# Attention heads turned three at a time and stacked by DMA, in a fused attention and expert layer

**Trace summary.** One profiled execution on the slowest core, in us unless ns is written; L12 is line 12 of the kernel. 1 busy time (PEld: TensorE's weight loads), 2 busy tenths in 40 slices (PEclk: granted clock), 3 DMA queues, 4 the chain that ended last, 5 costly groups with the idle time before them and its releaser, 6 DMA issues.

```text
span 888.8 us, 15746 instructions
## 1 busy us (share of the span) xinstructions
PE 712.6 (80%) x5254; PEld 576.9 (65%) x5254; DVE 646.9 (73%) x1566; ACT 468.6 (53%) x954; POOL 379.1 (43%) x347
## 2 busy tenths in 40 slices
PE   0447887887888888788878888888938999999994
PEld 0235766666666666676657677766726888888883
DVE  2467678777778878687787877885492867677797
ACT  0123436263664645556545465563515777777762
POOL 2265354476734639545144851443300000065673
PEclk9996779798999999999979999998978999999998
DMA  5120210203022021100000100000084487888752
GB/s 138 33 83 13 73 61 25 90 24 105 13 73 86 1 94 34 67 13 3 14 13 17 43 6 15 13 3 23 29 252 153 132 250 248 248 287 287 232 165 83
DMA packets 51623, 78.73 MB, mean 89 GB/s; under 512 B 6122, under 2 KB 31703, under 8 KB 51543
## 3 DMA queue, kind: packets, MB, share of 16 engines
q1 hardware_dynamic: 47447, 69.34, 24.5%
q0 software_dynamic: 4096, 8.40, 3.1%
HBM read 47.30 MB, written 29.88 MB: 87 GB/s over the span
## 4 chain that ended last, share of the span: by engine, by line
PE 47%; DVE 26%; POOL 10%; DMA 6%; issue 5%; ACT 4%; SPq 1%; DVEq 0%; ACTq 0%; POOLq 0%
PE bank L1520 10%; PE bank L1538 6%; DVE mx L1170 5%; DMA QK<-mT 5%; PE bank L1364 4%; PE bank L1542 3%; POOL stk_q L606 3%; PE bank L1292 3%; DVE xn L873 3%; POOL stk_k L606 2%; PE bank L1349 2%; PE bank L1367 2%; POOL expert_rows L648 2%; PE bank L1309 2%; PE bank L1365 2%
## 5 line engine op out<-in xcount | busy, mean ns | idle before, releaser
L687 ACT ACTIVATE prob<-bank 128x384 f32<-128x384 f32 x256 | 125.3, 491 | 171.2 <-PE bank L1295 170.4
L1170 DVE TENSOR_REDUCE mx<-bank 128x3 f32<-128x384 f32 x256 | 135.3, 553 | 41.2 <-PE bank L1367 39.8
L667 POOL DMA_INDIRECT QK<-expert_outs,out_at x64 | 66.1, 1032 | 177.3 <-PE bank L1520 147.4
L719 ACT ACTIVATE QK<-bank 120x512 fp32r<-120x512 f32 (+1 forms) x192 | 110.4, 600 | 37.0 <-PE bank L1349 36.3
L1364 PE MATMUL bank<-QK 120*128 120x256 f32 x256 | 105.1, 410 | 29.0 <-DVE mx L1170 27.9
L606 POOL TENSOR_TENSOR stk_q<-rot_q,stk_q 128x640 fp32r<-128x640 f32 x32 | 50.8, 1589 | 168.9 <-ACT stk_q L743 168.8
L1237 DVE TENSOR_TENSOR QK<-vaug,QK 128x512 fp32r<-128x512 f32 x124 | 86.1, 697 | 42.2 <-ACT QK L800 40.0
L1292 PE MATMUL bank<-QK 122*128 122x256 f32 x256 | 93.0, 363 | 16.8 <-DMA QK<-mT 16.8
L1364 PEld LDWEIGHTS bank<-QK 120*128 120x128 f32 x256 | 56.2, 219 | 43.5 <-DVE mx L1170 38.1
L648 POOL DMA_INDIRECT expert_rows<-xn,place_of x64 | 64.9, 1014 | 39.8 <-DVE place_of L1024 25.0
L1367 PE MATMUL bank<-mask_qk,identb 128*128 128x256 bf16 x256 | 80.0, 312 | 0.0
(11 more groups left out here) (230 smaller groups left out, 1729.1 us busy)
## 6 DMA issues: line engine op xcount, KB each, us to landing
wb<-weight_parts SPq DMA_DIRECT2D x46, 512.0 KB, 5.0
weight_parts<-wb SPq DMA_DIRECT2D x18, 512.0 KB
expert_outs<-prob SPq DMA_DIRECT2D x23, 256.0 KB, 4.6
xn<-in_L_ffn_W SPq DMA_DIRECT2D x16, 256.0 KB, 4.5
xn_parts<-xhl SPq DMA_DIRECT2D x16, 256.0 KB, 2.5
stk_q<-xn_parts SPq DMA_DIRECT2D x8, 512.0 KB, 4.8
expert_rows<-zeros SPq DMA_DIRECT2D x15, 256.0 KB, 3.6
rot_q<-expert_rows SPq DMA_DIRECT2D x12, 256.0 KB, 3.9
```

What stands on the lines that cost most here:

```text
L687: act_f(prob[:, h % P_SLOTS, :], ST_PS[h % 2][:, P:4 * P], ACT.Exp, scale=SCALE).then_inc(s_exp, 1)
L719: act_f(QK[0:rows, (par + 1) % 2, "qk".index(side), h0:h0 + 4, j * P:(j + 1) * P], B_PS[bank][0:rows, :].rearrange("p (h t) -> p h t", h=4 ...
L1170: V.tensor_reduce(mx[:, 0:3, h], ps[:, 0:3 * P].rearrange("p (a c) -> p a c", a=3), AX.X, ALU.max).then_inc(s_bfree[bank], 1)
```

**Old kernel.**

| what | value |
|---|---|
| median of 3 runs | 883.42 us (883.26 to 886.62) |
| profiled execution | 890.58 us, span 888.8 us |
| PE busy | 712.6 us (80%) |
| DVE busy | 646.9 us (73%) |
| ACT busy | 468.6 us (53%) |
| POOL busy | 379.1 us (43%) |
| attention stage, granted clock between 300 and 450 us | 0.95 |
| hardware DMA queue | 69.34 MB in 24.5% of 16 engines' span |

**Task.**

```python
xn = _layernorm(x, axis=-1)                      # x: 16 batches x 256 tokens x 128
# attention: 16 heads, content 8 + rope 32 = 40 columns
kv_c = x @ W_kv; kv_c = kv_c * rsqrt(mean(kv_c * kv_c) + EPS) * g_kv
q_c = x @ W_q
k = concat([heads(kv_c @ W_kdec), rope(heads(x @ W_krope))]); v = heads(kv_c @ W_vdec)
q = concat([heads(q_c @ W_qdec), rope(heads(q_c @ W_qrope))])
attn = softmax(where(causal, q @ k.T * scale, -inf)); out = (attn @ v) @ W_o
# experts: 8, the best two of each token, and a shared one (x is xn in both)
probs = softmax(x @ Wg); vals, idx = top_k(probs, 2); weights = vals / (sum(vals) + EPS)
y = silu(x @ W1 + b1) @ W2 + b2                  # 128 -> 512 -> 128, per expert
out = sum(weights * y[idx]) + 0.1 * (silu(x @ Ws1 + bs1) @ Ws2 + bs2)
x + attention(xn) + experts(xn)
```

**Patch.** The rotated heads are no longer stacked before they are turned. TensorE turns three heads (120 columns of the rotated tile) at a time; ScalarE evicts the high part from PSUM, VectorE subtracts it from the same PSUM bank for the low part. Heads are laid out so that group i of the three holds heads 0 to 5, 6 to 10 or 11 to 15, and eighteen DMAs per batch, each of 40 partitions and five or six heads, place the parts in the 120 rows of `QK` (3.9 MB per batch). GpSimd adds the two products of the rotation; its stacking is gone. Each step has one head of maxima, spread over two turns, and the maxima's transpose and DMA come in two halves. The weights' columns are reordered at the start in smaller copies. In the expert part the sums of gathered rows are spread over passes 17 to 30, the last chunks' among them, and a chunk's store follows earlier.

```diff
+HEADS_OF = (range(0, 6), range(6, 11), range(11, 16))
+TG = H // 3 + 1
+HP = 3 * TG
 STEPS = H
...
-UNITS_AT = {
...
-BY_DVE = (("t", 0, "q", 0), ("t", 0, "q", 4), ("t", 1, "k", 4), ("t", 1, "q", 4))
...
+SHIFT = 2
+MAX_AT = 6
+ORDERS = (("q", 0), ("q", 1), ("k", 0), ("k", 1))
+PROJ_AT = {4: 0, 7: 1, 10: 2, 13: 3}
+PIECE_AT = {5: (0, 0), 6: (0, 1), 8: (1, 0), 9: (1, 1), 11: (2, 0), 12: (2, 1), 14: (3, 0), 15: (3, 1)}
+ROPED_AT = {7: (2, 0), 10: (2, 1), 13: (2, 2), 0: (1, 3)}
+TURNED_AT = {8: (2, 0, 0), 9: (2, 0, 1), 11: (2, 1, 0), 12: (2, 1, 1), 14: (2, 2, 0), 15: (2, 2, 1),
+             1: (1, 3, 0), 2: (1, 3, 1)}
+MROWS_AT = {14: (1, 0), 6: (0, 1)}
...
+def units_at(s):
+    units = [(1, ("m", s - MAX_AT)) if s >= MAX_AT else (0, ("m", s - MAX_AT + H))]
+    if s in TURNED_AT:
+        ahead, order, half = TURNED_AT[s]
+        units.append((ahead, ("t", order, half)))
+    if s in MROWS_AT:
+        ahead, half = MROWS_AT[s]
+        units.append((ahead, ("n", half)))
+    return units
+UNIT_NO = {}
+for _b in range(-3, B + 1):
+    for _s in range(STEPS):
+        for _ahead, _what in units_at(_s):
+            if 0 <= _b + _ahead < B:
+                UNIT_NO[_b + _ahead, _what] = len(UNIT_NO)
...
-ADD_AT = {25: 0, 26: 1, 27: 2, 28: 3}
+ADD_AT = {17: ((0, 0),), 18: ((0, 1),), 19: ((1, 0),), 20: ((1, 1),), 21: ((2, 0),), 22: ((2, 1),), 23: ((3, 0),),
+          24: ((3, 1),), 25: ((4, 0), (4, 1)), 26: ((5, 0),), 27: ((5, 1),), 28: ((6, 0),), 29: ((6, 1),),
+          30: ((7, 0), (7, 1))}
+STORE_AT = {19: 0, 21: 1, 27: 2, 28: 3, 29: 4, 30: 5}
...
-        stk = {(s, j): sb(f"stk_{s}{j}", [P, H, KQ if s == "q" else KK], F32R)
-               for s in "qk" for j in range(NT)}
+        hs = sb("heads_high", [P, 2, TG, T], F32R)
+        ls = sb("heads_low", [P, 2, TG, T], F32R)
...
+            def place_max(beta, half):
+                sp.wait_ge(s_mT, 2 * beta + half + 1)
+                sp.dma_start(QK[KQ:KK, beta % 2, 0, half * GH:(half + 1) * GH, :].bitcast(F32),
+                             mT[:, half, :].bitcast(F32)).then_inc(s_mrow[half], 16)
+            def restack(beta, side, i):
+                n, heads = "qk".index(side), HEADS_OF[i]
+                if i == 0:
+                    k = UNIT_NO[beta, ("t", 2 * n + 1, 1)]
+                    sp.wait_ge(s_bfree[bank_of(k)], FREE_NO[k])
+                at_least(sp, s_st, (beta - 2) * H + heads[-1] + 1)
+                for row, part in enumerate((hs, hs, ls) if side == "q" else (hs, ls, hs)):
+                    sp.dma_start(QK[row * D:(row + 1) * D, beta % 2, n, heads[0]:heads[-1] + 1, :].bitcast(F32),
+                                 part[i * D:(i + 1) * D, n, 0:len(heads), :].bitcast(F32)).then_inc(s_rk[side][i], 16)
             def turn(b, par):
                 if known(b):
-                    sp.wait_ge(s_mT, b + 1)
-                    sp.dma_start(QK[KQ:KK, par, 0, :, :].bitcast(F32), mT[:, :].bitcast(F32)).then_inc(s_mrow, 16)
...
+                if known(b + 2):
+                    sp.wait_ge(s_xh, b + 3)
+                    sp.wait_ge(s_xl, b + 3)
+                    sp.dma_start(parts_d[:, :, (b + 2) * T:(b + 3) * T].bitcast(F32),
+                                 xhl[:, par, :, :].bitcast(F32)).then_inc(s_xst[par], 16)
+                if known(b + 1):
+                    if b == -1:
+                        sp.wait_ge(s_ones, 1)
+                    for i in range(3):
+                        restack(b + 1, "k", i)
+                if known(b):
+                    place_max(b, 1)
                 e = weights_at(b)
                 if e is not None:
...
+                if known(b + 2):
+                    for i in range(2):
+                        restack(b + 2, "q", i)
...
-            def stack_low(b, side, j):
...
-            def stack_again(b, side, j):
...
+            nc.gpsimd.memset(QK[3 * P // 4:KK, :, 1, :, :].bitcast(F32), 1.0).then_inc(s_ones, 1)
+            pool.wait_ge(s_ones, 1)
+            def add_turned(beta, order):
+                n = order % 2
+                pool.wait_ge(s_pfree[1], 4 * beta + order + 1)
+                if side_of(order) == "q":
+                    pool.wait_ge(s_pfree[0], 4 * beta + order + 1)
+                nc.gpsimd.tensor_tensor(r[n][:, 0:H, DC:D], r[n][:, 0:H, DC:D], t2[n][:, :, :], ALU.add).then_inc(s_rot, 1)
...
+            def part_heads(beta, order, half):
+                side, j = ORDERS[order]
+                k, n = UNIT_NO[beta, ("t", order, half)], "qk".index(side)
+                ps = B_PS[bank_of(k)][0:KQ, 0:TG // 2 * P].rearrange("p (g t) -> p g t", t=P)
+                sc.wait_ge(s_bfill, k + 1)
+                for i in range(3):
+                    at_least(sc, s_rk[side][i], 16 * 3 * beta)
+                act_f(hs[0:KQ, n, half * TG // 2:(half + 1) * TG // 2, j * P:(j + 1) * P], ps,
+                      ACT.Copy).then_inc(s_hi, 1)
+            def put_max(beta, half):
+                k = UNIT_NO[beta, ("n", half)]
+                sc.wait_ge(s_bfill, k + 1)
+                at_least(sc, s_mrow[half], 16 * beta)
+                act_f(mT[:, half, :], B_PS[bank_of(k)][0:2 * GH, 0:T], ACT.Copy).then_inc(s_mT, 1)
...
-                        act_f(stk[side, j][:, :, 0:D], r[side][:, :, :], ACT.Copy).then_inc(s_hi[side], 1)
+                    for ahead, what in units_at(s):
+                        if known(b + ahead) and what[0] == "t":
+                            part_heads(b + ahead, *what[1:])
+                        if known(b + ahead) and what[0] == "n":
+                            put_max(b + ahead, what[1])
...
-                V.tensor_tensor(out[:, :, DC:D], out[:, :, DC:D], t2[:, :, :], ALU.add).then_inc(s_rot[side], 1)
...
-            def place_stack(b, what, par):
...
+            def head_max(beta, h):
+                k = UNIT_NO[beta, ("m", h)]
+                dve.wait_ge(s_bfill, k + 1)
+                V.tensor_reduce(mx[:, 0:3, h], B_PS[bank_of(k)][:, 0:3 * P].rearrange("p (a c) -> p a c", a=3),
+                                AX.X, ALU.max).then_inc(s_bfree[bank_of(k)], 1)
+            def take_low(beta, order, half):
+                side, j = ORDERS[order]
+                k = UNIT_NO[beta, ("t", order, half)]
+                at = (slice(0, KQ), "qk".index(side), slice(half * TG // 2, (half + 1) * TG // 2), slice(j * P, (j + 1) * P))
+                dve.wait_ge(s_hi, raw_no(beta, order, half) + 1)
+                V.tensor_tensor(ls[at], B_PS[bank_of(k)][0:KQ, 0:TG // 2 * P].rearrange("p (g t) -> p g t", t=P), hs[at],
+                                ALU.subtract).then_inc(s_bfree[bank_of(k)], 1)
...
+                    if s in MROWS_AT:
+                        ahead, half = MROWS_AT[s]
+                        if known(b + ahead):
+                            negative_max(b + ahead, half)
+                    ahead, (_, h) = units_at(s)[0]
+                    if known(b + ahead):
+                        head_max(b + ahead, h)
+                    if known(b + 2) and s in PIECE_AT:
+                        rotate(b + 2, *PIECE_AT[s])
+                    if s in TURNED_AT:
+                        ahead, order, half = TURNED_AT[s]
+                        if known(b + ahead):
+                            take_low(b + ahead, order, half)
...
+            def add_experts(c, k):
+                if k == 0:
+                    dve.wait_ge(s_g[c], 16 * 8)
+                    if c < 2:
+                        dve.wait_ge(s_ye, c + 1)
+                else:
+                    dve.wait_ge(c_g, 4 * (c + 1))
+                for t in range(4 * c, 4 * c + 4):
+                    ins = V.scalar_tensor_tensor(out=xres[:, t, :], in0=gy[:, t, k, :], scalar=wgt[:, t, k:k + 1],
+                                                 in1=xres[:, t, :], op0=ALU.mult, op1=ALU.add)
                     if k == 0:
-                        dve.wait_ge(c_g, 4 * (c + 1))
-                ins.then_inc(s_fin, 1)
+                        ins.then_inc(c_g, 1)
+                if k == 1:
+                    ins.then_inc(s_fin, 1)
             activation_low(0)
             for m in range(NP):
                 activation_low(m + 1)
                 if m:
                     read_out(m - 1)
-                if m in ADD_AT:
-                    add_experts(ADD_AT[m])
+                for c, k in ADD_AT.get(m, ()):
+                    add_experts(c, k)
             read_out(NP - 1)
-            for c in range(len(ADD_AT), CHUNKS):
-                add_experts(c)
...
-                if h == 0:
-                    pe.wait_ge(s_mrow, 16 * (b + 1))
+                if h % GH == 0:
+                    pe.wait_ge(s_mrow[h // GH], 16 * (b + 1))
                 at_least(pe, s_exp, n - 1)
...
+            def bank_free(k):
+                if k < 2:
+                    return
+                beta, what = UNIT_AT[k - 2]
+                if what[0] == "n":
+                    pe.wait_ge(s_mT, 2 * beta + what[1] + 1)
+                else:
```

(180 more changed lines are left out.)

390 lines of the change are left out of this document (135 added, 255 removed), and 6 rows, old and new, of the table UNITS_AT.

**Effect.** Change in run time: +2.0%.

The kernel got slower: 903.17 us as the median of 10 runs against 886.13 us of the kernel before, ratio 1.0195, 95% interval [1.0173, 1.0217]. The forecast was 811 us. The profiled execution of the kernel after took 902.63 us, span 900.9 us, 12.1 us more than the profiled span before.

A forecast was written before the change was run, and what follows sets the result against it. No engine filled the 37.5 us attention turn; lockstep waits bound it, and with VectorE near 88% busy about 33 us was expected. Sum: 883 - 68 (turns) - 8 (end) + 4 (start) = 811 us, range 785 to 848.

The forecast's parts named there:

- That step: Attention turn: stacking goes to queues VectorE doesn't wait for and the maxima transfer is hidden; 37.5 to about 33 us.
- The size: Stacking transfers in attention: 3.9 MB a turn, 12 us at the queue's average of 318 GB/s.
- The way to the other side: Attention stacking on 40 rows runs at, say, 100 GB/s, setting a 40 us turn, about 915 us; slower: 0.06.
- the chain of waits: Attention before the change: waits walk from VectorE to GpSimd and through a 3.06 us maxima transfer once per turn.
- The arithmetic of VectorE: Attention turn: loses 2.1 and 3.2 us, gains 4.4 us (eight subtractions of 0.55 us) and 0.6 us; stays about 29 us.
- The last sums at the end: Kernel's end: four expert-sum chunks of about 2.2 us each, spread over earlier passes, save 8 us.
- The start: Kernel's start: small weight copies add some 4 us.
- The term of the turns: Attention: each turn 4.5 us less, over 15 full turns 68 us.

**Why the prediction was wrong.**

**The main cause.** The prediction had a turn of attention fall from 37.5 to about 33 us, because stacking went to queues that VectorE does not wait for; that another engine might wait for them was put at nothing. That step failed. TensorE does wait for them: the maxima of a batch begin four steps after the last subtraction of its keys, TensorE comes through these steps in under 5 us, and the first third of the stacked keys lands 8.2 us (median) after its first DMA is issued. So TensorE stands 3.2 to 5.1 us once a turn, and comes back at half its clock. With the stacking left out from the third batch on, the kernel took 830.9 us and the turn 33.1 us; with it, 903.2 and 37.6 us. The stacking's transfers cost 72 us, all that the rest of the change had won in the turns and more.

**It is bytes in flight, not issues.** With the same eighteen DMAs per batch and 44% of their bytes the kernel took 835.0 us, 4 us above the run without stacking, which is within the spread of the runs, and the turn was the same 33.1 us. The forecast weighed the 3.9 MB that stacking moves per turn by the queue's average of 318 GB/s, 12 us, and held it harmless. The size failed, and so did the question: what counts is not the sum over the turn (the share of the queues was 0.41) but the landing of one third in one window. The keys' 1.97 MB took 15.6 us, 126 GB/s. With only the keys' bytes cut to 44% the kernel took 850.3 us, so most of the loss lies in the keys' window.

**The way to the other side was named and given too small a chance.** The sentence on it had transfers on 40 rows at a time at 100 GB/s that set a turn of 40 us; measured were 126 GB/s and 37.6 us, and a slower kernel had 6% of the chances. One number against it could be had: the only transfer in the chain of waits, 32 KB of maxima rows, took 3.06 us there, so that three 240 KB DMAs within four steps could not be taken as hidden. With 32 of the 40 rows per DMA, 80% of the bytes, the kernel took 836.9 us and the turn was 33.2 us: the keys then landed in 9.9 us. A fifth of the bytes less took more than a third off the 15.6 us, so that the shape of the DMA counts beside its size.

**The clock.** A stall is paid twice. The windows view of the kernel after shows the granted clock of TensorE around one stall: nothing runs for 3.7 us, then it is at 0.50 (1.2 GHz) for 6.1 us, then at 1.00 (2.4 GHz).

```profile
548.50:552.20 3.70, 0.00 (x0) 0.00 (x0) 1.41 (x8) 0.48 (x1) 0.87 (x1) 0.90 0.47 134
552.20:558.30 6.10, 6.05 (x36) 4.57 (x37) 1.91 (x5) 0.86 (x2) 2.25 (x2) 0.50 0.58 177
558.50:564.50 6.00, 5.74 (x49) 4.50 (x51) 4.79 (x13) 3.38 (x9) 2.11 (x2) 1.00 0.02 5
```

Over 150 us the mean clock was 0.92, and 0.99 where stacking was left out.

**The change-over was not looked at.** The prediction had no term for the way from the last batch of attention to the experts. It cost 12.8 us, and the last batch's scores 8.9 us more. The second half of a batch's maxima now comes in the batch's own turn; in the last turn VectorE first makes the experts' block lists, some 21 us, and SyncE waits for those maxima rows before it issues the experts' zero fills, 16 us of issues. With that one DMA given to ScalarE's queue the experts' first rows were loaded at 668.9 in place of 697.4 us and the kernel took 891.7 us, ratio 1.0053 [1.0033, 1.0072] to the kernel before. That the lists hold back the last maxima was read from the trace and not tried.

**What was right.** The arithmetic of VectorE (551 ns for a subtraction of 384 columns, 0.55 us forecast) and the turn without transfers (33.1 us, 33 forecast). The last sums at the end gave 5.4 us of the 8 forecast, since the last gathers on GpSimd now end the chain, with a transfer of 3.0 us behind them. The start became 8.4 us shorter where 4 us more were forecast; the cause of that stays open. The run without stacking, 830.9 us, less the 12.8 and 8.9 us of the change-over and the last batch, is 809 us, an estimate that lies near the 811 forecast. The term of the turns is borne out (fifteen turns 66.3 us shorter, 68 forecast), but the nearness of the sum is in part luck: in that run the start came out 9.7 us shorter where 4 us more were forecast. What made the kernel slower are two things that the sum held at nothing, the window of the keys and one queue's order.

**Order on a queue moves waits, and does not remove them.** With all maxima rows on ScalarE's queue the scores' wait for them fell from 5.1 to 1.3 us in four turns, and the stall before the keys grew from 15.8 to 19.7 us; the time stayed that of the run with only the last DMA moved, 891.1 and 891.7 us.

**What to carry to other kernels.**

When work moves from an engine to DMA, price it by the window between its producer and its first reader, with the landing time of that shape of transfer, not by the queue's average load; the engine that got faster shortens that very window. Look at how many rows a DMA has before its bytes: 32 rows landed in 9.9 us where 40 rows took 15.6 us. And follow each in-order queue over the end of a stage: a DMA that moves a few steps later holds back all that stands behind it.

**What the runs showed of the hardware.**

In the kernel after, 65% of the 6 KB packets of the stacking (150 to 600 us) took less than 1.5 times the shortest, 233 ns, and 35% a median of 447 ns; with 32 rows the slow ones were 96%, at 476 ns. A 40-row DMA posted 11 landings and a 32-row DMA 16.

Which partitions a copy reads makes a difference at the same size: of the 5 KB packets of the kernel after (120 in a batch from either range, batches 3 to 14), 6% of the queries' copies out of partitions 40 to 79 took over 1.5 times the shortest, 195 ns, but 37% of those out of partitions 80 to 119.

The Trainium skill, on the page "DMA: Bandwidth & Descriptors", section "Why a DMA increments its semaphore by 16 and not by 1", says that the count of engines is the largest one up to 16 that divides the slowest dimension, which gives 10 engines for 40 rows and 16 for 32, and that the issuing sequencer writes the missing increments itself. The trace agrees: ten landings and one more with 40 rows, sixteen and none more with 32.

The Trainium skill, on the page "SBUF — State Buffer", section "Door 1: The DMA port swizzle", says that four neighbouring partitions share a port, and that partitions 0 to 31 share theirs with 32 to 63, and 64 to 95 with 96 to 127. By that rule, if each engine takes neighbouring rows, four of the ten engines of a 40-row DMA from partition 0 or 80 share two ports, none of those of one from partition 40 does, and all sixteen engines of a 32-row DMA share eight in pairs. The packets agree on the reading side: 35% slow from partition 0, 37% from 80 and 6% from 40, and 96% of the 6 KB packets with 32 rows. They do not agree on the writing side, where two of the three copies out of partitions 40 to 79 would share ports too, nor wholly with 32 rows, where 67% of the packets out of partitions 40 to 71 were slow. Four packets of 447 ns against two of 476 ns also make a 32-row DMA take about half of the time of a 40-row one, an estimate; the landings of all keys fell less, from 15.6 to 9.9 us. No run here was made with the same rows moved to other partitions, so that the port as the cause is supported by these comparisons and not shown.

SyncE's issues of the stacking DMAs stretched from 0.72 to as much as 2.27 us with all bytes and fell back to about 0.72 us with 44% of them: here a long issue was a symptom of the transfers ahead of it.
